# The last chunk's scan additions moved two expert tiles forward in the queue of additions behind the loop

**Profile.** One profiled execution on the slowest core, in us unless ns is written; L12 is line 12 of the kernel. 1 busy time (PEld: TensorE's weight loads), 2 busy tenths in 40 slices (PEclk: granted clock), 3 DMA queues, 4 the chain that ended last, 5 costly groups with the idle time before them and its releaser, 6 DMA issues.

```text
span 806.1 us, 13844 instructions
## 1 busy us (share of the span) xinstructions
PE 658.0 (82%) x4602; PEld 431.3 (54%) x4602; DVE 681.5 (85%) x883; ACT 420.1 (52%) x910; POOL 595.8 (74%) x371
## 2 busy tenths in 40 slices
PE   2734976579888799987989888998879888989992
PEld 1523754345565555555656555655646555655661
DVE  5868856699999999999999999999979999997120
ACT  1323665675565456655556555655636555652320
POOL 3728810057788899898988989998888889898442
PEclk9965988679999899999999999999989999999997
DMA  7972659999846744754584466548436643432231
GB/s 208 370 284 91 194 182 304 313 276 256 189 110 131 151 92 106 162 125 93 119 178 100 90 156 145 105 106 175 113 68 153 147 103 81 107 66 40 46 43 24
DMA packets 66275, 116.97 MB, mean 145 GB/s; under 512 B 12104, under 2 KB 46496, under 8 KB 64160
## 3 DMA queue, kind: packets, MB, share of 16 engines
q1 hardware_dynamic: 44048, 88.78, 39.3%
q0 software_dynamic: 19824, 27.16, 19.8%
q10 hardware_dynamic: 2336, 0.15, 0.2%
HBM read 80.78 MB, written 35.27 MB: 144 GB/s over the span
## 4 chain that ended last, share of the span: by engine, by line
DVE 39%; POOL 23%; issue 13%; PE 11%; DMA 10%; ACT 2%; another core or an unknown queue 1%; SPq 0%; DVEq 0%; POOLq 0%; ACTq 0%
DVE ring L965 20%; POOL ring L461 11%; DVE pb L956 10%; DMA out_dram<-pool,tab 6%; POOL out_dram L455 4%; POOL out_dram L448 4%; DVE pool L997 2%; POOL pool L441 2%; PE py L1215 2%; DMA ring<-in_L_attn_x_dram 2%; DMA ring<-xs_d 2%; POOL w2x L424 1%; PE fb L1204 1%; PE fa L1204 1%; PE py L1152 1%
## 5 line engine op out<-in xcount | busy, mean ns | idle before, releaser
L461 POOL TENSOR_TENSOR ring<-ring,bc 128x1024 f32<-128x1024 f32 (+1 forms) x127 | 305.8, 2425 | 28.5 <-DVE state L972 25.2
L965 DVE TENSOR_TENSOR_SCAN ring<-ring,state,pb 128x512 f32<-128x512 f32 x256 | 313.8, 1267 | 5.0 <-ACT ring L608 0.5
L608 ACT ACTIVATE ring<-late,aneg 128x512 f32<-128x512 f32 x256 | 164.5, 726 | 0.0
L956 DVE TENSOR_TENSOR pb<-fb,bc 128x1024 f32<-128x1024 f32 x128 | 157.3, 1229 | 2.2
L1215 PE MATMUL py<-w2x,pool 128*128 x568 | 143.6, 399 | 0.0
L448 POOL DMA_INDIRECT out_dram<-pool,tab x71 | 113.5, 1599 | 37.4 <-ACT pool L687 12.5
L1204 PE MATMUL fa<-w,pool 128*128 x284 | 135.5, 600 | 1.8 <-ACT pool L668 1.8
L1204 PE MATMUL fb<-w,pool 128*128 x284 | 134.8, 598 | 0.7 <-DVE pool L1000 0.7
L441 POOL DMA_INDIRECT pool<-xn_d,tab x71 | 71.3, 1004 | 77.0 <-PE fb L1092 34.2
L1215 PEld LDWEIGHTS py<-w2x,pool 128*128 128x128 f32 x568 | 109.8, 204 | 13.4
L1137 PE MATMUL py<-ring,fold 128*32 128x128 f32 x2048 | 70.7, 280 | 27.7 <-POOL ring L461 27.6
(11 more groups left out here) (211 smaller groups left out, 724.9 us busy)
## 6 DMA issues: line engine op xcount, KB each, us to landing
late<-dd_d SPq DMA_DIRECT2D x256, 128.0 KB
bc<-bc_d SPq DMA_DIRECT2D x64, 256.0 KB
w<-in_L_ffn_w_dram SPq DMA_DIRECT2D x16, 512.0 KB, 7.7
ring<-in_L_attn_x_dram SPq DMA_DIRECT2D x8, 512.0 KB, 4.5
out_dram<-ring SPq DMA_DIRECT2D x8, 512.0 KB, 6.9
xn_d<-w2x SPq DMA_DIRECT2D x8, 512.0 KB, 8.3
dd_d<-pool SPq DMA_DIRECT2D x8, 512.0 KB, 5.2
dd_d<-ring SPq DMA_DIRECT2D x8, 512.0 KB, 5.7
```

The source lines that it names most:

```text
L461: return po.tensor_tensor(r, r, bc[:, u // G % 2, 1, states, :].rearrange("p n c -> p (n c)"), ALU.mult)
L608: ins = ac.activation(ring[:, u % RING, n, :], dd[:, u % 2, 0, :], ACT.Exp, scale=aneg[:, NH * g + n:NH * g + n + 1])
L956: ve.tensor_tensor(pb[:, :].rearrange("p (n c) -> p n c", n=2), pd[:, :].rearrange("p (o c) -> p o c", o=1).to_broadcast([P, 2, CH]), bc[: ...
L965: ve.tensor_tensor_scan(r, r, pb[:, CH * m:CH * m + CH], state[:, NH * g + n:NH * g + n + 1], ALU.mult, ALU.add).then_inc(S["scan_done"], 1)
```

**Starting point.**

| what | value |
|---|---|
| time, median of 3 runs | 809.93 us (807.66 to 810.51) |
| the profiled execution: its time | 807.84 us |
| its span | 806.1 us |
| TensorE busy | 658.0 us, 82% |
| VectorE busy | 681.5 us, 85% |
| ScalarE busy | 420.1 us, 52% |
| GpSimd busy | 595.8 us, 74% |
| chain that ended last: VectorE, GpSimd, issue, TensorE, DMA | 39%, 23%, 13%, 11%, 10% |

**Computes.**

```python
xn = _layernorm(x, axis=-1)                       # x: (2, 2048, 256)
x = x + attn_ref(xn, ...) + ffn_ref(xn, ...)
# attn_ref: sort the tokens by cluster, then along the sorted tokens
#   h = exp(d_t * A) * h + (d_t * u_t) * b_t ;  y_t = sum_n h * c_t  (16 states), plus D * u ; then back to token order
# ffn_ref: for the two best experts e of a token, weighted by probs:
#   (silu(x @ w1[e]) * (x @ w3[e])) @ w2[e]
```

**Modification.**

`LAST_SCANS` names the expert tile behind whose addition the last chunk's four scan additions stand. It is 65 before (UNITS is 64) and 63 after. The same constant is read by `landed_expert`, which counts how many additions must have landed for a given tile, so the waits of `add_expert` and of ScalarE's `evac_y` follow it.

```diff
-        LAST_SCANS = UNITS + 1
+        LAST_SCANS = UNITS - 1
```

**Effect.** The edit hardly moved the run time (-0.36%).

The changed kernel takes 805.54 us (median of 22 runs) where the kernel before takes 807.96 us (22 runs on the same chips); the ratio is 0.9964 with a 95% interval of 0.9949 to 0.9979, that is 2.9 us less (1.7 to 4.1). One of the 22 runs of the changed kernel stood apart, 897.81 us at a granted clock of 0.74 where the others had 0.92 to 0.94; it counts in the median and not in the ratio, and the two medians by themselves differ by 2.4 us. The three runs from which the forecast started had a median of 809.93 us; the 22 runs of that kernel reach from 803.5 to 812.0 us.

What follows compares the result with a forecast made beforehand. The prediction took the serial chain of scatter-additions behind the loop as setting the end: 753.10 + 4.5 + 10.24 + 6 x 4.45 = 794.5 us against 796.58, 2.0 us less; likeliest kernel time 807.9 us, range 806.0 to 809.8.

Steps and rivals of the forecast that it cites:

- the chain of additions sets the end: Behind the loop: scatter-additions into one output, late behind the scan block, set the end; last addition 796.58 us before, 794.5 forecast.
- the 4.69 us of idle time ahead of tile 65: GpSimd's chain before the scan block: taken as waiting for tiles, 4.69 us ahead of tile 65.
- at most some 4.5 us: End of the chain: last addition can't start before the last tile ends, 791.7 us, limiting the gain to some 4.5 us.
- The scan block: Four scan additions behind the loop: forecast to hold the chain for 10.24 us, from 757.6 to 767.8 us.
- the step at 4.45 us: Chain behind the scan block: 4.45 us per addition, six from tile 64 to tile 70, ending at 794.5 us.
- the first scan addition one step behind tile 63: Start of the moved scan block: 4.5 us behind tile 63's addition at 753.10, so 757.6 us.
- The start of the sum: Tile 63's addition behind the loop, taken as issued at 753.10 us, as in the kernel before.
- TensorE isn't held: Tile writes behind the loop: tile 64 lands about 772 us, before tile 67's write is due at 775.79.
- The slower end of 818 us: Scan block taking 20 us holds tile 67; end 10 us later than forecast; slower by over 0.5% had chance 0.03.
- the level: Whole kernel's starting time, from which the gain was taken: 809.93 us, median of three runs; likeliest time after 807.9 us.

**Why the gain came about as forecast and the time lay below the range.**

**The main cause.** Behind the loop, additions into the output run one after the other, each after the landing of the one before (the four scan additions among themselves excepted). TensorE brings a tile every 6.26 us up to tile 68, while the chain needs about 4.5 us for one. So with the four scan additions behind tile 65 the step to that tile took 6.26 us, 1.8 us of it for want of data; then came the scan block, whose data had been there since 754.5 us, and from there on the chain ran late to the end. With the block behind tile 63 each addition follows the landing of the one before and none has to wait longer for its tile; the last addition came 1.51 us sooner, counted from GpSimd's last multiplication in the loop, 1.38 us in a second profile. With the block left out altogether, so that the output lacks it, the tail was 3.22 us shorter than before: of a block that takes 10 us, 3.2 us had shown at the end, and the move hid about half of that. With the block behind tile 70, the last, the tail was 6.96 us longer than before and the time 0.75% up.

**The path.** The forecast said that the chain of additions sets the end and that the last tile, written at 791.7 us, doesn't. That held: in the changed kernel every step from tile 64 to tile 70 follows a landing, and the last addition is issued 3.78 us behind the start of the last write. Three readings beside it were off. Not every addition waits for the landing of the one before: the four scan additions are issued 1.86 us apart, which is in the measured block of 10 us and so changes nothing in the sum. The forecast took the 4.69 us of idle time ahead of tile 65 as a wait for the tile; only 1.8 us of it were, the rest was the landing of the addition before. And it put at most some 4.5 us as there to win, from the end of the last write (796.58 - 791.7 is 4.9). With the block left out only 3.22 us came: tile 69's addition waits for its tile even then, and tile 70's follows one step of 4.48 us behind it.

**The terms.** The scan block was put at 10.24 us and measured 10.01; the step at 4.45 us and measured 4.47; the first scan addition one step behind tile 63, 4.5 us, and measured 4.45. The start of the sum, tile 63 at 753.10 us, was taken over as it stood and came at 753.72: the addition of tile 62 ahead of it, the same work in both kernels, took 753.72 - 748.17 = 5.55 us to the next one, where it took 753.10 - 748.52 = 4.58 us before. So 2.0 us were forecast and the profile showed 1.5 to 1.6. That step is so long because the landing took 4.80 us; single landings vary by that much, and the chain passes it on to the end. From tile 63's addition to the last one it was 41.26 us, against 43.48 before: 2.2 us less.

**No held tiles.** The forecast that TensorE isn't held by the later landing of tile 64 was right: it landed at 772.11 us (772 forecast), and the tiles are written within 0.05 us of their times before. The slower end of 818 us, by a block that takes twice as long, didn't come: it took 10.01 us.

**The step that failed: the level.** The forecast took 2.0 us off 809.93 us, the median of three runs. Those three stood high: 22 runs of the same kernel have a median of 807.96 us, 2.0 us lower, and reach from 803.5 to 812.0. So the forecast of 807.9 us was too high by about the whole gain, and the range of 806.0 to 809.8 us, centred on it, missed the measured 805.54 us. Of the 2.4 us between the two, 2.0 are the level and 0.4 the gain, which was 2.4 between the medians. With 2.0 us off 807.96 the forecast would have been 806.0 us. Two warnings were in sight: the profiled execution of the kernel before took 807.84 us, and the three runs lay 2.85 us apart, while the range left only 1.9 us to either side. As a ratio the forecast was 0.9975, inside the measured 0.9949 to 0.9979.

**What stays open.** The times say 2.9 us (1.7 to 4.1) and in a repetition 2.3 us (0.2 to 4.6, a ratio of 0.9971); the two tails say 1.4 to 1.5. Part of that gap lies in single landings. Each of the two profiles of the changed kernel has one slow landing, 4.80 and 4.50 us, where its others on the chain behind the loop took 3.56 to 3.93; on the chain of the kernel before no landing took over 3.92. From the chain of waits of the first profile and of the repetition (start us, us to landing):

```profile
748.17 4.80 DMA out_dram<-pool,tab
```

```profile
782.83 4.50 DMA out_dram<-pool,tab
```

At the length of the others the tails would be about 1.1 and 0.7 us shorter and the gain 2.6 and 2.1 us, an estimate from these landings. Why they were slow isn't shown, nor whether the kernel before has as many in other executions. The part ahead of the tail holds the same instructions in the same order, so what is left may be scatter. It may also be that the kernel before, whose chain hangs on two tiles, pays in some executions when TensorE's tiles come late behind the loop (the last write came 49.9 us behind GpSimd's last multiplication in the loop in five of the eight profiles of these two kernels and of those with the block elsewhere or left out, and 50.7 to 50.9 in three). One profile of the kernel before can't settle that. A speed-up ahead of the tail isn't excluded by these runs either.

**Sooner isn't better by itself.** With the block one tile sooner still, behind tile 62, GpSimd waited 5.58 us for the last copy of the scan's result and the time was that of the kernel before (ratio 1.0000, 0.9977 to 1.0023; in the same series the block behind tile 63 had a median of 804.76 us and behind tile 62 one of 807.91). One tile later than the change, behind tile 64, the last addition came 3.86 us behind the last write, as with the change, 3.78; its ratio to the kernel before, 0.9997 (0.9968 to 1.0025), doesn't tell it from either.

**What the skill says of such a chain.** The Trainium skill, page "DMA: Bandwidth & Descriptors", section "Rules for kernel authors", tells an accumulating DMA to wait for the semaphore of an earlier access of the same bytes, as another write that lands in between is lost. That is the reason for the waits of this chain; no run here leaves out a wait between additions that may touch the same row. The same page, section "Anatomy of one DMA — SWDGE (gpsimd) path", puts the fixed cost of one transfer issued by GpSimd at about 2.0 us, most of it the confirmation that the last byte has landed. The trace agrees only in part: in the changed kernel tile 64's addition, issued at 768.18 us, took 3.93 us to land. GpSimd's own instruction is 1.58 us of that, and only the 2.35 us behind it are near the page's figure; for a step of this chain the whole measured time counts. Rows of that chain of waits (start us, us to landing):

```profile
768.18 3.93 DMA out_dram<-pool,tab
...
772.86 3.85 DMA out_dram<-pool,tab
...
786.32 3.56 DMA out_dram<-pool,tab
```

**What to carry to other kernels.**

In a serial chain fed by a slower producer, put the work whose data are ready where the chain would otherwise wait for data, and no sooner than its own data are there; what it costs is what shows when the work is left out (here 3.2 of 10 us before, 1.7 after), and a move of the work alone can't be expected to win more. Forecast a small change as a ratio, and take the level and its scatter from more runs than three where these differ among themselves by as much as the gain. Compare tails of two profiles from an event that both have, not from the start of the span.

**What the runs showed of the hardware.**

The same scatter-addition of 128 rows took between 3.56 us (at 786.32) and 4.80 us (tile 62, at 748.17) from issue to landing within one tail of the changed kernel, while the DMA engines were busy 29% of the time from 741 us on. Tile 62's took 4.80 to 4.87 us in three of the eight profiles; in the other five the next addition was issued 4.41 to 4.64 us behind it. The part of the program ahead of the tail, the same in all kernels, ended (by the start of GpSimd's last multiplication) between 737.5 and 741.8 us in eight profiles. And the label of a wait with several semaphores is no proof: the waits ahead of two tile writes were put down to a DMA before and to TensorE after, with 1.80 us of idle time in all four cases.
